# Four batch elements through each layer in one pass in place of two passes over pairs

## The chip, the cores and the metric

One core of a Trainium2 chip runs the kernel. The metric is device time in microseconds, the median of the runs of one program. The engines are TensorE (PE; its weight loads are PEld), VectorE (DVE), ScalarE (ACT), GpSimd (POOL) and SyncE (SP), which issues the transfers. Each has its own queue and works through it in order; semaphores tie them together.

## The reference, cut to what matters

The input `x` has 4 batch elements of 256 tokens x 128; each has a context of 512 tokens x 128. Eight layers follow, each `x = x + layer(layernorm(x))`, all in float32:

```
a0: attention, 16 heads of 64, over 512 context and 256 own tokens, masked
f0: mixture of 8 experts + 1 shared, hidden 256, silu(x W1) * (x W3), top 2 of 8
a1: attention, 16 heads of 8, over 512 context tokens, masked
f1: mixture of 8 experts + 1 shared, hidden 64, silu, top 2
a2: one head of 128, causal, over 256 context tokens
f2: mixture of 8 experts, hidden 512, gelu, top 2, with a layernorm behind it
a3: as a1, with biases and a mask per element
f3: mixture of 4 experts + 2 shared, hidden 512, relu, top 2
```

All experts are computed for all tokens and weighted by the routing, which is zero for experts not chosen. Batch elements don't meet: every layer of an element needs only its own layer before.

## The kernel before, in words

A loop of two iterations (`Fori(0, B // 2)` on every engine) takes two batch elements, r = 0 and 1, through all eight layers: `RUNS` is the list (a0,0), (a0,1), (f0,0), (f0,1), ... (f3,1), and every engine walks this list in its own program. What runs beside what is written out by hand: each phase is given the run that comes after it, and does that run's layernorm (`ready_spread`, `ready_normed`, `turn_x`, `ready_tokens`), routing (`route`, `ready_logits`, `ready_router`, `ready_weights`) and first products (`begin`) at fixed places in its own steps. At the end of an iteration the engines drain, SyncE (L405 to L450) waits for the stored output, clears the semaphores and sets the engines going again; the context, `x` and masks of the next two elements are loaded by `load_pair` (L345) during f3. The large weights of f0, f2 and f3 share one buffer `big` and are loaded in every iteration (`load_big`, L413). At the very start SyncE issues the ten loads of `load_pair`, then seven early weights (L335), then 70 small ones (L339).

In a0 one step is one pair of heads for 128 queries; the bias step is L1338 on VectorE. The mixtures add each expert's output on VectorE at L1658; in f1 to f3 the routing weights are turned and copied once for each element at L1664. a2 is a short chain that begins with the products of L855.

a1 and a3 (`attention`: TensorE L719, ScalarE L1073, VectorE L1405) run both elements as one pipeline of 2 x 16 pairs; a pair is two heads for 128 queries. In step p TensorE makes the scores of pair p (L733), VectorE adds the bias and takes the maximum twice (L1417), ScalarE takes the exponential twice (L1081); two steps later TensorE turns the probabilities (L749), VectorE and ScalarE copy half of them each (L1426, L1088), and after four pairs TensorE multiplies with the values (L776) and VectorE normalizes (L1435, L1436). Keys and queries of four heads at a time are "stacked": four products by TensorE (L608), one ScalarE step that writes a scaled part (L1150), one VectorE step that adds the other (L1505). For element 0 this is done at the start. For element 1 the eight stacks and the values go one at a time through PSUM bank 7, at steps written in a table:

```
        LATER = [(0, True), (1, True), (0, False), (1, False), (2, True), (2, False), (3, True), (3, False)]
        LATER_AT = dict(zip((4, 8, 9, 12, 13, 16, 17, 21), LATER))
        VALUES_AT = 20
```

where (2, True) is the keys of group 2 and (2, False) its queries. TensorE makes a stack at the end of its step p; ScalarE's part is the last thing of its step p; VectorE adds at step p + 1 behind its two bias steps, its copy and, at some steps, the normalization:

```
                    if p >= 2:
                        copy_turned(p - 2)
                    c, k = divmod(p - per - 2, per)
                    if c >= 0 and k == 3:
                        normalize(c)
                    if p - 1 in LATER_AT:
                        stacked(t, 1, *LATER_AT[p - 1])
```

Before the next stack TensorE waits for that addition. GpSimd masks the queries by head (L526). The finished output of element 0 is turned and multiplied at steps 24 and 25, in bank 7 too.

Of the kernel before, what the change touches and what calls it, by code (L numbers as in the profile page):

```python
# [22 lines left out]
P = 128  # L23
# [13 lines left out]
RUNS = [(t, r) for t in PHASES for r in range(2)]  # L37


def build(nc, a, out):  # L40
# [12 lines left out]
    with ExitStack() as ctx:  # L53
# [53 lines left out]
        ctxT = sb("ctxT", [P, 2, S2])  # L107
        kvT = sb("kvT", [P, KV0])
        xnT = sb("xnT", [P, 2, S])
        mask_u8 = sb("mask_u8", [P, 2, 2, S2], U8)  # L110
# [15 lines left out]
        bias3 = (bias0[:, 0:S2], vals[:, 5, 0:S2])  # L126
        vals_pad = vals[:, 0:2, :].rearrange("p a b -> p (a b)").rearrange("p (k h r) -> p k h r", k=CT, h=HEADS)
# [8 lines left out]
        on = sb("on", [P, NT, D])  # L136
# [20 lines left out]
        def sem(name):  # L157
# [6 lines left out]
        loaded = sem("loaded")  # L164
        go = {e: sem("go_" + e) for e in ("pe", "act", "dve", "pool")}

        names = ["bv_wide", "bv_out", "bo3", "stats", "rstd", "normed", "xT", "xnT", "x_done", "vals_zeroed", "four_times",
                 "big0_loaded", "big2_loaded", "big3_loaded", "dve_step", "pool_step", "stored", "ended"]
# [12 lines left out]
        nums = sorted(x.num for x in s.values())  # L181
        assert nums == list(range(nums[0], nums[0] + len(nums)))
# [41 lines left out]
        def before(t, r, name):  # L224
# [3 lines left out]
            return once * nth(t, r) + more * min(nth(t, r), 2)  # L228

        def since(t, r, name):  # L230

            if r == 0:
                return 0
            if t == "a2":
                return {"proj": 1 + NT, "scores": NT, "biased": NT, "exped": NT, "turned": NT, "pt_dve": NT,
                        "y": NT}.get(name, 1)
            if t[0] == "a":
                nj, nch, units = len(proj_jobs()), HEADS // ATT[t]["hpc"], HEADS * NT
                assert t == "a0"
# [3 lines left out]
                        "av": HEADS * NT // 2, "y": NT}.get(name, nch)  # L243
# [3 lines left out]
                    "r_act": 3 if t == "f1" else 1}.get(name, 1)  # L247
# [41 lines left out]
        def evicted(r, g, keys):  # L289

            if (r, g, keys) == (1, 3, False):
                return 18
# [37 lines left out]
        def _(sp):  # L330
# [81 lines left out]
            with sp.Fori(0, B // 2) as i:  # L412
# [35 lines left out]
                for e in go:  # L448
                    sp.sem_inc(go[e], 1)
# [1333 lines left out]
```

## Time and profile before

| | |
|---|---|
| median of 3 runs | 1256.06 us (1255.78 to 1257.5) |
| the profiled execution | 1251.4 us, of it the span from first to last instruction 1249.7 us |
| mean granted TensorE clock | 0.946 of full speed |
| busy share of the span | PE 85%, PEld 63%, DVE 62%, ACT 56%, POOL 8% |
| transfers | 32.68 MB, mean 26 GB/s |

The rows further down give times in us from the span's start. A row of one line of the kernel ("by line") gives the count, the duration in ns as least/median/most, and when the first and the last of them began; these are used as markers of where each element is. A row of the timeline has start, duration, engine, line, operation, output<-inputs, and in brackets the idle time of that engine before it with what ended it. "SPq" is SyncE's queue issuing a transfer.

### The profile page before, as it was taken

The page shows a single profiled execution, that of the slowest core. Times are in us where ns is not written, and L with a number is a line of the kernel's source. Part 1 is how long each engine was busy: PE and PEld are TensorE (multiplying, and loading weights), DVE is VectorE, ACT ScalarE, POOL GpSimd, SP SyncE. Part 2 cuts the span into 40 slices and gives each one's busy share as a digit, 9 for nine tenths or more (in the row PEclk, how much of TensorE's full clock was granted, in tenths as well). Part 3 has the DMA queues.
Part 4 walks back from the last instruction along what each step waited for, and adds up shares of the span by engine and source line. Part 5 has one row for each costly group of instructions (what it writes and reads, how often), then busy time and mean ns, then how long its engine had stood idle before and what let it go on. Part 6 is the DMA issues. An engine that isn't in the chain of part 4 may idle for free. (4 is left out here: it accounts for less than half of the span.)

```text
span 1249.7 us, 27425 instructions
## 1 busy us (share of the span) xinstructions
PE 1067.4 (85%) x10504; PEld 793.1 (63%) x10504; DVE 774.6 (62%) x2418; ACT 696.8 (56%) x1402; POOL 106.0 (8%) x181
## 2 busy tenths in 40 slices
PE   3989999997877897888959899999978779968888
PEld 1567577874455894456926665778745558934578
DVE  3586488558865436795235864875587754368932
ACT  1566377338763445784415663763487634457843
POOL 2000000101011201000000000001110112010000
PEclk9999999998897997799979999999988989978999
DMA  5500000013000003001040000000120000030010
GB/s 143 146 2 2 1 2 3 1 46 92 2 2 1 1 1 102 1 2 52 5 120 1 2 2 1 2 2 1 61 76 2 2 1 1 1 102 2 2 52 9
DMA packets 36340, 32.68 MB, mean 26 GB/s; under 512 B 6295, under 2 KB 28526, under 8 KB 36078
## 3 DMA queue, kind: packets, MB, share of 16 engines
q1 hardware_dynamic: 36206, 30.88, 8.5%
q8 instruction: 86, 1.41, 0.5%
q14 instruction: 48, 0.39, 0.1%
HBM read 30.35 MB, written 0.52 MB: 25 GB/s over the span
## 5 line engine op out<-in xcount | busy, mean ns | idle before, releaser
L1081 ACT ACTIVATE prob<-prob,negmax 128x512 f32<-128x512 f32 x256 | 171.5, 722 | 1.1
L921 PEld LDWEIGHTS ps<-big,keysT 128*128 128x128 f32 x1184 | 144.6, 192 | 8.2 <-DVE keysT L1648 4.4
L921 PE MATMUL ps<-big,keysT 128*128 128x128 f32 x1184 | 146.6, 276 | 2.8 <-DVE keysT L1648 2.7
L1338 DVE CUSTOM_DVE_ANT_0 prob<-ps,bias 128x768 f32<-128x768 f32 x128 | 121.3, 952 | 42.5 <-PE ps L648 42.2
L1417 DVE CUSTOM_DVE_ANT_0 prob<-ps,bias 128x512 f32<-128x512 f32 x192 | 124.6, 686 | 35.2 <-PE ps L733 33.5
L1212 ACT ACTIVATE keysT<-ps,bup_f 128x256 f32<-128x256 f32 x244 | 102.2, 478 | 57.3 <-PE ps L897 57.0
L1030 ACT ACTIVATE prob<-prob,negmax 128x768 f32<-128x768 f32 x128 | 120.0, 937 | 13.1 <-DVE negmax L1338 7.2
L897 PE MATMUL ps<-xnT,big 128*128 128x256 f32 x448 | 107.3, 384 | 5.0 <-ACT keysT L1212 5.0
L1658 DVE SCALAR_TENSOR_TENSOR tok<-ps,comb,tok 128x128 f32<-128x128 f32 x192 | 57.5, 344 | 81.5 <-PE ps L921 78.9
L749 PEld LDWEIGHTS ps<-ident,prob 64*128 64x128 f32 x2048 | 94.6, 151 | 17.3 <-issue 12.8
L648 PE MATMUL ps<-keysT,qm 64*128 64x512 f32 (+1 forms) x512 | 98.8, 502 | 7.5 <-DVE qm L1323 2.9
L685 PE MATMUL ps<-probT,vals 128*64 128x128 f32 x1536 | 98.0, 277 | 2.8 <-DVE probT L1346 2.8
L749 PE MATMUL ps<-ident,prob 64*128 64x64 f32 x2048 | 94.6, 235 | 6.5 <-ACT vals L1156 6.5
L1088 ACT COPY probT_heads<-ps 128x512 f32<-128x512 f32 x128 | 75.3, 588 | 36.6 <-PE ps L749 33.9
L1037 ACT COPY probT<-ps 128x384 f32<-128x384 f32 x128 | 61.3, 479 | 60.7 <-PE ps L661 59.9
L733 PE MATMUL ps<-kst,qst_m 64*128 64x512 f32 x256 | 70.2, 535 | 28.5 <-DVE negmax L1417 27.0
L897 PEld LDWEIGHTS ps<-xnT,big 128*128 128x128 f32 x448 | 81.6, 192 | 17.4 <-ACT keysT L1212 6.5
L1426 DVE COPY probT_heads<-ps 128x512 f32<-128x512 f32 x128 | 87.9, 687 | 1.5 <-PE ps L749 1.3
L685 PEld LDWEIGHTS ps<-probT,vals 128*64 128x64 f32 x1536 | 82.6, 137 | 7.3 <-DVE probT L1346 3.2
L733 PEld LDWEIGHTS ps<-kst,qst_m 64*128 64x128 f32 x256 | 28.3, 199 | 89.0 <-issue 84.0
L661 PEld LDWEIGHTS ps<-ident,prob 64*128 64x128 f32 x1536 | 65.0, 139 | 31.0 <-issue 17.2
L661 PE MATMUL ps<-ident,prob 64*128 64x64 f32 x1536 | 73.2, 226 | 12.8 <-DVE probT L1346 6.6
(190 smaller groups left out, 1596.3 us busy)
## 6 DMA issues: line engine op xcount, KB each, us to landing
big<-in_L_ffn_We_dram SPq DMA_DIRECT2D x4, 1024.0 KB, 7.4
big<-in_L_ffn_W_dram SPq DMA_DIRECT2D x4, 1024.0 KB, 7.8
big<-in_L_ffn_We_dram SPq DMA_DIRECT2D x16, 128.0 KB, 5.3
big<-in_L_ffn_rw_dram SPq DMA_DIRECT2D x2, 1024.0 KB, 5.5
big<-in_L_ffn_sw_dram SPq DMA_DIRECT2D x4, 512.0 KB, 8.4
tok<-in_ctx_dram SPq DMA_DIRECT2D x6, 256.0 KB, 3.2
ctxT<-in_ctxT_dram SPq DMA_DIRECT2D x6, 256.0 KB, 3.8
wkv<-in_L_xattn_Wkv_dram SPq DMA_DIRECT2D x1, 1024.0 KB, 7.3
```

The costliest lines, as they stand in the source:

```text
L648: x = mm(ps[:, 2 * j + bank, 0:hi - lo], qm[d, c, P * qt:P * qt + P], keysT[d, c, lo:hi], start=True, stop=True)
L661: x = tr(ps[:, 4 + g, 64 * k:64 * k + 64], prob[q, u % 4, P * k:P * k + P], ident[q, q])
L685: x = mm(ps[rows * j:rows * j + rows, 6, P * qt:P * qt + P], vals[:, k, 64 * h:64 * h + 64], probT[:, turned_at(2 * m + j) + k, :], start= ...
L733: mm(ps[:, j, :], qst_m[d, h, P * qt:P * qt + P], kst[d, c, :], start=True, stop=True) \
L749: m = tr(ps[:, 2 + 2 * (p % 2) + g, n:n + 64], prob6[q, (2 * p + j) % 6, P * k:P * k + P], ident[q, q])
L897: m = mm(ps[:, u % 4, 0:S], w_up[t][:, e, P * c:P * c + P], xnT[:, r, :], start=True, stop=True)
L921: m = mm(ps[:, 4 + n % 2, P * k:P * k + P], hT[:, u % 8 // 2, u % 2, P * k:P * k + P], w, start=(c == 0), stop=(c == nch - 1))
L1030: f(p, p, ACT.Exp, bias=negmax[:, u:u + 1], scale=-1.0, accum_out=lsum[:, h, qt:qt + 1]) \
L1081: f(p, p, ACT.Exp, bias=negmax[:, u % 32:u % 32 + 1], scale=-1.0).then_inc(s[t + "_exped"], 1)
L1212: f(h, ps[:, u % 4, 0:S], {"f1": ACT.Silu, "f2": ACT.Gelu, "f3": ACT.Relu}[t], bias=b_up[t][:, col:col + 1]).then_inc(s[t + "_act"], 1)
L1338: v.tensor_tensor_reduce(out=prob[:, u % 4, 0:nk], in0=sc, in1=bias0[:], scale=-scale, scalar=NEVER, op0=ALU.add, op1=ALU.min, accum_out=n ...
L1417: v.tensor_tensor_reduce(out=prob6[:, u % 6, :], in0=ps[:, u % 2, :], in1=bias, scale=-scale, scalar=NEVER, op0=ALU.add, op1=ALU.min, accu ...
```

## The change

The loop is gone: `RUNS` has four elements for each phase, so all four go through a layer before the next begins, and each weight is loaded once. `x` is loaded to its place for each element; the context buffers alternate (r % 2), as do the small per-element tiles `xnT`, `comb`, `gl` and `on`. Loads of elements 2 and 3, of their transposed contexts and of the masks of a3 stand on SyncE behind waits. a1 and a3 are one pipeline of 4 x 16 pairs each; the places of the eight stacks of an element are written relative to the element before, with the first keys at step 8 in place of 4, the queries of groups 0 and 1 together at step 9 in the two halves of bank 7, and VectorE's addition ahead of its copy and normalization. The output of the element before moves from steps 8 and 9 of an element to steps 10 and 11. The counts of all waits become multiples of r. The diff, cut to its core (of the last piece, VectorE's steps of a1 and a3, the removed lines are left out; the pieces before it are SyncE, GpSimd, TensorE and ScalarE in this order):

```diff
-RUNS = [(t, r) for t in PHASES for r in range(2)]
+ELEMENTS = 4
+RUNS = [(t, r) for t in PHASES for r in range(ELEMENTS)]
...
-        tok = sb("tok", [P, 2, CT + NT, D])
-        X = tok[:, :, CT:CT + NT, :]
-        xin = sb("xin", [P, 2, NT, D])
+        ctx_tok = sb("ctx_tok", [P, 2, CT, D])
+        X = sb("X", [P, ELEMENTS, NT, D])
...
-        LATER = [(0, True), (1, True), (0, False), (1, False), (2, True), (2, False), (3, True), (3, False)]
-        LATER_AT = dict(zip((4, 8, 9, 12, 13, 16, 17, 21), LATER))
+        LATER = [(0, True), (0, False), (1, False), (1, True), (2, True), (2, False), (3, True), (3, False)]
+        LATER_AT = (8, 9, 9, 12, 13, 16, 17, 21)
         VALUES_AT = 20
+        PAIRS = HEADS * NT // 2
+
+        def later_jobs(p):
+
+            return [(r, *job) for r in range(1, ELEMENTS) for at, job in zip(LATER_AT, LATER) if at == p - PAIRS * (r - 1)]
...
+        def last_of(r, g, keys):
+
+            return (1, False) if r and (g, keys) == (0, False) else (g, keys)
+
         def values_evicted(r):
 
-            return 17 if r else 9
+            return 9 * r + (8 if r else 9)
 
         def stacked_at(r, g, keys):
 
-            return stack_out(g, keys) if r == 0 else ps[:, 7, 0:S2 if keys else S]
+            if r == 0:
+                return stack_out(g, keys)
+            if keys:
+                return ps[:, 7, 0:S2]
+            return ps[:, 7, S:2 * S] if g == 1 else ps[:, 7, 0:S]
...
+            def load_element(r):
+
+                one = slice(r, r + 1)
+                for dst, src in (
+                        (X[:, r], a["x"][one].rearrange("o (t p) d -> p (o t) d", p=P)),
+                        (ctx_tok[:, r % 2], a["ctx_1024"][one].rearrange("o (t p) d -> p (o t) d", p=P)),
+                        (mask_u8[:, r, :], a["mask0"][one, :].broadcast_to([P, S2]))):
+                    sp.dma_start(dst, src).then_inc(loaded[r], 16)
+
+            def load_contextT(r):
+                sp.dma_start(ctxT[r], a["ctxT"][r:r + 1].rearrange("o d s -> d (o s)")).then_inc(ctxT_loaded, 16)
+
+            load_element(0)
             for j, n in enumerate(("g1", "b1", "g2", "b2")):
                 early(gb0[:, j:j + 1], col("L0_xattn_" + n))
             early(wkv0[:], a["L0_xattn_Wkv"])
             early(wq0[:], a["L0_xattn_Wq"])
             early(wo0[:], a["L0_xattn_Wout"].rearrange("(c p) o -> p c o", p=P))
+            load_element(1)
+            load_contextT(0)
+            load_contextT(1)
...
+            for r in (2, 3):
+
+                sp.wait_ge(s["normed"], before("a0", r - 2, "normed") + CT + NT)
+                load_element(r)
+
+            sp.wait_ge(s["x_done"], before("f0", 0, "x_done"))
+            for r in (2, 3):
+                load_contextT(r)
+            for r in range(ELEMENTS):
+                sp.dma_start(mask_u8[:, r, :], a["mask3"][r:r + 1, :].broadcast_to([P, S2])).then_inc(mask3_loaded, 16)
+
+            sp.wait_ge(s["x_done"], before("a1", 0, "x_done"))
+            for e in range(0, 8, 4):
+                load_big("big2_loaded", big_up[:, e:e + 4, :], a["L2_ffn_W1"][e:e + 4].rearrange("e d f -> d e f"))
+                load_big("big2_loaded", big_dn[:, e:e + 4], a["L2_ffn_W2"][e:e + 4].rearrange("e (c p) o -> p e c o", p=P))
+
+            sp.wait_ge(s["x_done"], before("a3", 0, "x_done"))
...
+            def masked_queries(t, r, lo, hi):
+
+                for h in range(lo, hi):
+                    pool.wait_ge(s[t + "_ev_dve"], added(r, h // 2, False))
+                    if r:
+                        pool.wait_ge(s[t + "_scores"], 2 * PAIRS * (r - 1) + 8 * (h // 2) + 8)
+                    nc.gpsimd.tensor_scalar(qst_m[:, h, :], qst[:, h // 2, :], lane32[:, h % 2:h % 2 + 1], 1.0,
+                                            ALU.mult, ALU.mult).then_inc(s[t + "_qm"], 1)
...
+                    first = HALF if r in (0, ELEMENTS - 1) else HALF - 2
+                    masked_queries(t, r, 0, first)
+                    ready_next(*RUNS[n + 1])
+                    masked_queries(t, r, first, HALF)
...
+                def later_projection(r, g, keys):
+
+                    if (g, keys) == (0, True):
+
+                        pe.wait_ge(s["xnT"], before(t, r, "xnT") + 1)
+                    elif (g, keys) == (3, False):
+
+                        pe.wait_ge(s[t + "_ev_act"], values_evicted(r))
+                    else:
+
+                        pe.wait_ge(s[t + "_ev_dve"], added(r, 0, True) if (g, keys) == (1, False) else added(r, g, keys) - 1)
+                    if (g, keys) == (1, True) and r >= 2:
+
+                        pe.wait_ge(s["x_done"], before(t, r - 2, "x_done") + NT)
+                    stack(t, r, g, keys)
...
+                    for job in later_jobs(p):
+                        later_projection(*job)
+                    if 1 <= r < ELEMENTS and i == VALUES_AT - PAIRS:
+
+                        pe.wait_ge(s[t + "_ev_dve"], added(r, 3, True))
+                        stack_values(t, r, 7)
+                    if 1 <= r < ELEMENTS and i == 10:
+                        if r < ELEMENTS - 1:
+
+                            pe.wait_ge(s[t + "_ev_dve"], added(r + 1, 1, False))
+                        turn_normalized(r - 1, 7)
+                    if 1 <= r < ELEMENTS and i == 11:
+                        outputs(r - 1, 7)
+                    if r < ELEMENTS - 1 and i == 6:
+
+                        pe.wait_ge(s[t + "_ev_dve"], added(r, 3, False))
+                        turn_x(t, r + 1)
+                    if r == ELEMENTS - 1 and i == 13:
+
+                        pe.wait_ge(s["x_done"], before(t, r, "x_done"))
                         turn_x(*after)
-                    if p == 32:
+                    if r == ELEMENTS - 1 and i == 15:
...
+                    for job in later_jobs(p):
+                        stacked(t, *job)
+                    if 1 <= r < ELEMENTS and i == VALUES_AT - PAIRS:
+
+                        act.wait_ge(s[t + "_av"], nch * r)
+                        values_out(t, r, 7)
+                    if 1 <= r < ELEMENTS and i == 10:
+                        copy_normalized(r - 1, 7)
+                    if r < ELEMENTS - 1 and i == 6:
+                        ready_tokens(t, r + 1)
...
+                for p in range(ELEMENTS * PAIRS + 2):
+                    r, i = divmod(p, PAIRS)
+                    if r < ELEMENTS:
                         add_bias(2 * p)
                         add_bias(2 * p + 1)
+                    if p < 2:
+                        for g, keys in EARLIER[4 + 2 * p:6 + 2 * p]:
+                            stacked(t, 0, g, keys)
+                    for job in later_jobs(p - 1):
+                        stacked(t, *job)
                     if p >= 2:
                         copy_turned(p - 2)
                     c, k = divmod(p - per - 2, per)
                     if c >= 0 and k == 3:
                         normalize(c)
+                    if 1 <= r < ELEMENTS and i == 2:
+                        add_output_bias(r - 1)
+                    if 1 <= r < ELEMENTS and i == 11:
+                        add_output(r - 1, 7)
+                    if r < ELEMENTS - 1 and i == 1:
+                        ready_spread(t, r + 1)
+                    if r < ELEMENTS - 1 and i == 3 and t == "a3":
+                        link(mask_bias(t, r + 1))
+                    if r < ELEMENTS - 1 and i == 4:
+                        ready_normed(t, r + 1)
+                    if r == ELEMENTS - 1 and i == 7:
                         ready_spread(*after)
+                    if r == ELEMENTS - 1 and i == 10:
                         ready_normed(*after)
+                    if r == ELEMENTS - 1 and i == 15:
                         ready_logits(*after)
+                    if p == ELEMENTS * PAIRS + 1 and after[0] != "f1":
```

## Rows read from the trace of the kernel before

**Rows 1.** By line, L1338: bias steps of a0, elements 0 and 1, second pass element 0

```profile
L1338 DVE CUSTOM_DVE_ANT_0 prob<-ps,bias x32: 924/951/959, 39.9 to 114.0; 128x768 f32<-128x768 f32 x32
L1338 DVE CUSTOM_DVE_ANT_0 prob<-ps,bias x32: 948/955/959, 142.8 to 213.5; 128x768 f32<-128x768 f32 x32
L1338 DVE CUSTOM_DVE_ANT_0 prob<-ps,bias x32: 924/952/959, 663.1 to 737.1; 128x768 f32<-128x768 f32 x32
```

**Rows 2.** By line, L1262: statistics of the next element, in f0

```profile
L1262 DVE BATCH_NORM_STATS2 stats<-tok x4: 274/280/285, 231.1 to 255.9; 128x6 f32<-128x128 f32 x4
```

**Rows 3.** By line, L1664: routing weights of f1, f2, f3, and f3 in pass two

```profile
L1664 DVE COPY combT<-ps x2: 405/405/405, 376.0 to 391.2; 9x256 f32<-9x256 f32 x2
L1664 DVE COPY combT<-ps x2: 404/404/405, 423.6 to 454.9; 8x256 f32<-8x256 f32 x2
L1664 DVE COPY combT<-ps x2: 401/403/405, 590.3 to 613.6; 6x256 f32<-6x256 f32 x2
L1664 DVE COPY combT<-ps x2: 401/403/405, 1209.2 to 1232.6; 6x256 f32<-6x256 f32 x2
```

**Rows 4.** By line, L855: first products of a2

```profile
L855 PE MATMUL ps<-ctxT,wq x4: 379/416/454, 399.9 to 407.4; 128*128 128x256 f32 x4
```

**Rows 5.** By line, L1417: a1 and a3 in pass one, a3 in pass two

```profile
L1417 DVE DVE_READ_ACCUMULATOR2_ANT negmax<- x64: 81/83/86, 280.8 to 358.9; 128x1 f32 x64
L1417 DVE DVE_READ_ACCUMULATOR2_ANT negmax<- x64: 81/83/86, 488.8 to 569.8; 128x1 f32 x64
L1417 DVE DVE_READ_ACCUMULATOR2_ANT negmax<- x64: 80/83/86, 1110.2 to 1188.8; 128x1 f32 x64
```

**Rows 6.** Timeline, SyncE and VectorE at the turn of the loop

```profile
633.03 9.30 SPq L414 DMA_DIRECT2D big<-in_L_ffn_We_dram  x10
633.56 0.43 DVE L1721 COPY tok<-xin 128x512 f32<-128x512 f32 x1 [5.88 <-DMA ctxT<-in_ctxT_dram]
```

**Rows 7.** Timeline, VectorE in f1

```profile
387.54 0.18 DVE L1605 TENSOR_TENSOR comb<-rt 128x16 f32<-128x16 f32 x1 [3.01 <-POOL rt L505]
```

**Rows 8.** Timeline, SyncE and VectorE at the start

```profile
8.63 0.44 SPq L335 DMA_DIRECT2D wo<-in_L_xattn_Wout_dram  x1
18.35 0.81 DVE L1308 TENSOR_SCALAR kvT<-ps,gb 128x512 f32<-128x512 f32 x1 [1.86 <-DMA wo<-in_L_xattn_Wout_dram]
```

**Rows 9.** Timeline, second half of the first a1

```profile
317.55 1.84 PE L776 MATMUL ps<-probT_heads,vals 128*32 128x256 f32 x16
319.86 0.69 DVE L1417 CUSTOM_DVE_ANT_0 prob<-ps,bias 128x512 f32<-128x512 f32 x1 [0.54 <-PE ps L733]
320.24 1.07 PE L776 MATMUL ps<-probT_heads,vals 128*32 128x256 f32 x16
321.82 0.69 DVE L1417 CUSTOM_DVE_ANT_0 prob<-ps,bias 128x512 f32<-128x512 f32 x1
...
325.00 0.69 DVE L1426 COPY probT_heads<-ps 128x512 f32<-128x512 f32 x1
325.98 0.41 DVE L1505 TENSOR_TENSOR qst<-ps,qst 128x256 fp32r<-128x256 f32 x1
326.45 1.94 PE L608 MATMUL ps<-ctxT,vals 128*32 128x512 f32 x8 [1.53 <-DVE qst L1505]
```

**Rows 10.** Stretches of a1: length, busy PE PEld DVE ACT POOL, clock, transfers

```profile
312.00:328.00 16.00, 12.11 (x150) 6.26 (x148) 11.68 (x33) 11.43 (x21) 1.87 (x4) 0.83 0.00 1
343.00:358.00 15.00, 11.50 (x185) 8.33 (x184) 14.75 (x46) 13.58 (x25) 0.94 (x2) 1.00 0.01 1
```

**Rows 11.** Groups by line, VectorE in the first a1; busy us, mean ns, idle

```profile
L1505 DVE TENSOR_TENSOR kst<-ps,kst 128x512 fp32r<-128x512 f32 x7 | 4.8, 685 | 0.2 <-ACT kst L1150 0.2
L1505 DVE TENSOR_TENSOR qst<-ps,qst 128x256 fp32r<-128x256 f32 x7 | 2.9, 414 | 0.0
L1436 DVE TENSOR_TENSOR on<-ps,linv 128x64 f32<-128x64 f32 x8 | 1.8, 224 | 0.3
L1435 DVE RECIPROCAL linv<-ps 128x8 f32<-128x8 f32 x8 | 1.6, 199 | 5.6 <-PE ps L758 5.6
```

More of the change, by code:

```diff
@@ L1074, in attention @@
                 hpc = ATT[t]["hpc"]
[L1075 removed]
+                per, nch = NT * hpc // 2, HEADS // hpc
                 def exps(u):
@@ new lines, in _ @@
+            ready_tokens(*RUNS[0])
+            for n, (t, r) in enumerate(RUNS):
+                after = RUNS[n + 1] if n + 1 < len(RUNS) else None
+                if t in ("a1", "a3") and r:
+                    continue
+                if t[0] == "f":
+                    mixture(t, r, after)
+                    continue
+                if t == "a2":
+                    act.wait_ge(s[t + "_proj"], since(t, r, "proj") + 1 + NT)
+                    nc.scalar.copy(vals[:, 2, 0:S], ps[:, 1, 0:S]).then_inc(s[t + "_ev_act"], 1)
+                    for qt in range(NT):
+                        act.wait_ge(s[t + "_biased"], since(t, r, "biased") + qt + 1)
+                        p = prob[:, qt, 0:S]
+                        f(p, p, ACT.Exp, bias=negmax[:, qt:qt + 1], scale=-1.0, accum_out=lsum[:, 0, qt:qt + 1]) \
+                            .then_inc(s[t + "_exped"], 1)
+                        if qt == 0:
+                            ready_tokens(*after)
+                    ready_router(*after)
+                elif t == "a0":
+                    evictions(r, proj_order(0))
+                    evictions(r, proj_order(1))
+                    attention_pairs(r, after)
+                else:
+                    for g, keys in EARLIER[0:6]:
+                        stacked(t, 0, g, keys)
+                    attention(t, RUNS[n + ELEMENTS])
@@ L1257, in link, with token_tiles, twice @@
                 dve.wait_ge(s["dve_step"], step[0])
-            def spread(src, lo, hi):
-                for k in range(lo, hi):
-                    ins = v.bn_stats(stats[:, k, :], src[:, k, :])
+            def token_tiles(t, r):
+                tiles = [(CT + k, X[:, r, k, :]) for k in range(NT)]
+                return [(k, ctx_tok[:, r % 2, k, :]) for k in range(CT)] + tiles if t == "a0" else tiles
+            def twice(lo):
+                return [(k, nrm[:, k, :]) for k in range(lo, CT + NT)]
@@ new lines, in _ @@
+            ready_spread(*RUNS[0])
+            ready_normed(*RUNS[0])
+            ready_context(*RUNS[0])
+            ready_normed_twice(*RUNS[0])
+            for n, (t, r) in enumerate(RUNS):
+                after = RUNS[n + 1] if n + 1 < len(RUNS) else None
+                if t in ("a1", "a3") and r:
+                    continue
+                dve.wait_ge(s["x_done"], before(t, r, "x_done"))
+                if t == "f0":
+                    dve.wait_ge(w_rest, N_REST)
+                if t[0] == "f":
+                    mixture(t, r, after)
+                    continue
+                if t == "a2":
+                    attention2(r, after)
+                    continue
+                if not (r and t[0] == "a"):
+                    start(t, r, 0)
+                start(t, r, 1)
+                if t == "a0":
+                    attention_pairs(r, after)
+                else:
+                    attention(t, RUNS[n + ELEMENTS])
```

498 lines of the change are left out of this document (176 added, 322 removed).

## The prediction

> **What bounds the kernel now.** I read the views in this order: the instructions of single lines, to find when the same step of each batch element starts; the timeline around the turn of the loop and inside the second attention; the groups by line; the stretches with busy times and granted clock. No engine is the bound all through: each phase has a limit of its own, so I made a ledger of time between markers, one marker per element and phase. The reader is to see two kinds of number in it.
>
> A *period* is the time from a marker of element 0 to the same marker of element 1 in one phase: a0 39.9 to 142.8, 102.9 us [rows 1]; f0 231.1 to 255.7 (the row's last start less 0.2 for the second tile), 24.6 [rows 2]; f1 15.2, f2 31.3, f3 23.3 [rows 3]; a2 399.9 to 407.1, 7.2 [rows 4]. Together 204.5. A *link* leads from the last element of a phase to the next phase: 88.3, 25.1, 17.1, 8.7, 16.5, 33.9 and 20.5 in the order of the phases, together 210.1 [rows 1 to 5]. The two head-by-head attentions a1 and a3 are pipelines over both elements, 32 pairs of steps each: 78.1 and 81.0 in the first pass, 78.6 for a3 in the second [rows 5]. The turn of the loop, f3's last marker to a0's first, is 613.6 to 663.1, 49.5 [rows 1, 3]. So the first pass is 39.9 + 204.5 + 210.1 + 159.1 = 613.6; the second runs 663.1 to 1232.6, 569.5, which is 4.2 less than the same ledger without the start; 2.4 of it lie in a3's pipeline, and half of the rest I take off, so a set of links is worth 209. The end is 1249.7 - 1232.6 = 17.1 [rows 3].
>
> **The change, part by part.** Of two passes over two elements it makes one over four: one set of links instead of two, three periods per phase instead of two, one pipeline per attention instead of two.
>
> *The turn* goes whole, -49.5. In it VectorE sat 5.88 us until the store, the semaphore clearing and the branch were through; the profile puts this down to a context load which SyncE issues while f3 runs, some 45 us earlier, so it can't have been that [rows 6]. What is late next is the ordinary a0 period, counted below.
>
> *Links*: one set goes, -209.
>
> *Periods*: one more of each, +204.5. For the middle elements I take the period of element 0, because the routing of the next element falls into it: in f1 VectorE waits 3.01 us for GpSimd's power before it can finish the element [rows 7]; only the last element is spared that. So f1 gets worse, and f0 and f3 gain nothing: what a link saves at the start of a mixture (its first products run beside the attention before) is paid by elements 1 to 3. An a0 followed by another a0 costs more too: its loop takes 74.1 (39.9 to 114.0) against 70.7 (142.8 to 213.5) where f0 follows [rows 1]. The second constants of f0 go as well; I cost them at nothing, since they lie beside the products of f0. If they were on the path, 1 us more would go.
>
> *Weights loaded once*: nothing. The reload is asked for at 633.03 within 9.30 us [rows 6], and f0 needs it some 200 us later; the loads of f2 and f3 have a whole attention as cover.
>
> *The start*: the first projections wait for the last of seven early weights, which is the 17th transfer of SyncE's queue, issued at 8.63; VectorE's first step that needs them starts at 18.35 [rows 8]. After the change it is the 10th, seven issues (0.44 us the row's own) and 1 MB earlier. Bounds: 0 (the queue still moves the 2 MB of weights) and 5; I take 4. Element 1's loads and the transposed context are pushed behind the early weights and in front of the 70 small ones, some 2.5 us on that queue; the small ones are first needed after 200 us. Loads of elements 2 and 3 stand on SyncE behind waits that end in a0, everything queued behind them is for f0 or later.
>
> *The pipelines*. A pair without other work takes 321.82 - 319.86 = 1.96 us [rows 9], 16 pairs 31.4; VectorE is what is full there (14.75 us busy of 15.00 [rows 10]). The mean pipeline of 79.2 is 31 x 1.96 = 60.8 plus 18.4, and this excess is what one later element costs: eight projections and the values that go one by one through bank 7, plus the first element's start. From now on there are three later elements per pipeline. For a middle one the excess X is bounded below by VectorE's own added work, 4 x 0.685 + 4 x 0.414 + 4 x (0.199 + 0.224) = 6.1 [rows 11], and above by 18.4. Rows 9 show what lies between: a query projection could have been added at 325.00, but VectorE first copied (0.69) and normalized, added at 325.98, and TensorE, which needs the bank, stood 1.53 us until 326.45. There are three such places per later element. The new order puts the addition ahead of copy and normalization, about 1.1 us each, 3.3 in all; two query projections now share the bank side by side. And next to these waits the granted clock is down: 0.83 over 312 to 328, 1.00 over 343 to 358 [rows 10]; a step of 16 products takes 1.84 at the lower level against 1.07 [rows 9]. I credit about 3 us for part of that going. X = 18.4 - 3.3 - 3 = 12, nearer the middle of the bounds than either end, so a middle element costs 43.4. Added waits: TensorE waits for the output of two elements back before the second key projection (behind it stand the scores of the next pair, for which VectorE and ScalarE wait), and for the last two additions before it turns the next tokens and the finished output. Each is bounded by 0 (the sum is made a step earlier) and 1.53; I leave them inside X. The masked queries and the root on GpSimd change places; both are wanted steps later, so nothing. A pipeline is then 79.2 - 3.3 + 2 x 43.4 = 162.7, two of them 325.4.
>
> **Sum.** 35.9 + 3 x 204.5 + 209 + 325.4 + 17.1 = 1200.9 us of span against 1249.7, so -48.8. The profiled execution itself took 1251.4, 1.7 more than its span and 4.7 less than the median of the runs, 1256.06; from the median the forecast is 1207 us.
>
> **A rule against it.** The rows show the clock at the lower level in just those stretches of a pipeline where bank 7 is handed on, and the change puts twice as many of these hand-overs into a pipeline. The Trainium skill, TensorE: Matmul & The Clock Gate, section "A second HAM failure mode: psum-queue depth-cycling", says that a kernel which cycled through PSUM banks idled so often in small steps that its clock swung between the two levels. By the rows alone the sum is 1207; by that rule it would be the last rival below.
>
> **Rivals.** *The clock stays up.* If the shorter waits no longer bring the lower level, X is near its low end, 8, and the last element saves 5: two pipelines of 79.2 - 5 + 2 x 39.4 = 153.0 give 1188. For it: between jobs the clock is 1.00. Against it: the waits don't vanish.
> *Bank 7 costs as before.* In a middle element the jobs of the next element meet the output of the one before, all in bank 7: X 17, nothing saved, pipelines of 79.2 + 2 x 48.4 = 176.0, which gives 1234. For it: six uses of the bank in six steps. Against it: the copy and the normalization are out of the way.
> *Slower.* The place is the middle of the two pipelines, the mechanism TensorE at 1.2 GHz throughout. It decides where a middle element takes more than 43.4 + 48.8 / 4 = 55.6 us. At the lower level TensorE, 77% busy in a quiet stretch (11.50 of 15.00 [rows 10]), needs 1.84 / 1.07 = 1.72 times as long, 1.32 x 31.4 = 41.4; four key projections of 1.94 [rows 9], four queries of half as many columns and the values add 13, three waits 4.6: 59 us, and 1207 + 2 x (79.2 + 118 - 162.7) = 1276. Against it: even in today's worst stretch the clock comes back.
>
> **Chances.** Forecast (1196 to 1220) 0.55, clock up 0.20, bank as before 0.18, slower 0.04, anything else 0.03 (a start without gain, periods of later elements that differ by a few us each). The range 1188 to 1230 takes in the forecast, most of the first rival and part of the second. A difference under 0.2%, 2.5 us, can't be told from none here. Faster 0.94, same 0.02, slower 0.04.
>
> **What would show it.** Right: first scores of a0 near 36 us; a0 elements 103 apart, f1 15, f2 31, f3 23; no idle VectorE of 5 us between elements; the additions of stacked keys right behind the second bias step; a1 from first to last pair about 162 with 42 to 45 per middle element, and fewer stretches of lower clock. Wrong: middle elements over 48, TensorE idle at the tenth to thirteenth pair of an element, or a mixture whose third element takes longer than its first.

## The result, and the profile after

The changed kernel takes 1198.93 us, the median of 4 runs (1197.67 to 1200.48), against 1255.92 for the kernel before on the same chip: 57.0 us less, a ratio of 0.9545 with a 95% interval of 0.9528 to 0.9561. The profiled execution took 1200.48 us, its span 1198.6 us, so span against span the change is worth 51.1 us. The two figures differ because the profiled execution of before stood 4.5 us under its median and that of after 1.6 us over its own.

The page of the kernel after: busy us, share of the span and instructions of each engine, and the granted clock of TensorE in 40 slices of 30 us, in tenths.

```profile
PE 1056.1 (88%) x10502; PEld 791.5 (66%) x10502; DVE 772.6 (64%) x2408; ACT 692.2 (58%) x1399; POOL 101.9 (9%) x177
PEclk9999999999999999998999987779998899998999
```

The transfers went from 32.68 to 20.18 MB. The clock's deepest dip is to be seen in slices 24 to 27, some 690 to 810 us: f1, a2 and the start of f2. Smaller ones lie in slice 19, the first element of a1, in 31 and 32, ahead of a3 and at its start, and in 37, the end of a3. The ledger is made from the same markers as before, by line (duration least/median/most in ns, start of the first and of the last):

```profile
L1363 DVE CUSTOM_DVE_ANT_0 prob<-ps,bias x32: 924/950/959, 34.1 to 108.2; 128x768 f32<-128x768 f32 x32
L1363 DVE CUSTOM_DVE_ANT_0 prob<-ps,bias x32: 924/950/959, 137.0 to 211.0; 128x768 f32<-128x768 f32 x32
L1291 DVE BATCH_NORM_STATS2 stats<-X x8: 275/280/286, 431.0 to 505.0; 128x6 f32<-128x128 f32 x8
L1442 DVE DVE_READ_ACCUMULATOR2_ANT negmax<- x128: 79/83/86, 530.0 to 685.4; 128x1 f32 x128
L1693 DVE COPY combT<-ps x4: 404/405/405, 702.3 to 750.1; 9x256 f32<-9x256 f32 x4
L877 PE MATMUL ps<-ctxT_two,wq x4: 379/466/613, 756.6 to 764.1; 128*128 128x256 f32 x4
L877 PE MATMUL ps<-vals,wq x4: 631/697/763, 773.7 to 784.4; 128*128 128x256 f32 x4
L1693 DVE COPY combT<-ps x4: 404/404/405, 804.5 to 898.5; 8x256 f32<-8x256 f32 x4
L1442 DVE DVE_READ_ACCUMULATOR2_ANT negmax<- x128: 79/83/86, 931.4 to 1091.1; 128x1 f32 x128
L1693 DVE COPY combT<-ps x4: 401/404/405, 1111.3 to 1182.4; 6x256 f32<-6x256 f32 x4
```

These answer [rows 1 to 5]. Three periods each, and the links between:

| | forecast, us | measured, us |
|---|---|---|
| start, to the first bias step of a0 | 35.9 | 34.1 |
| a0, three periods | 308.7 | 308.6 |
| f0 | 73.8 | 73.8 |
| a1 + a3, two pipelines | 325.4 | 155.4 + 159.7 = 315.1 |
| f1 | 45.6 | 14.6 + 16.9 + 16.3 = 47.8 |
| a2 | 21.6 | 7.2 + 9.9 + 10.2 = 27.3 |
| f2 | 93.9 | 94.0 |
| f3 | 69.9 | 71.1 |
| links | 209 | 210.7 |
| end | 17.1 | 16.2 |
| span | 1200.9 | 1198.6 |

Two lines are off by more than 2.5 us, in opposite directions: the pipelines by -10.3 and a2 by +5.7. f1 is off by +2.2. What follows is about these, the start and the weights.

The new order in a pipeline, VectorE's timeline in element 0 of a1 after: the stack's addition (L1532) stands right behind the second bias step (L1442), ahead of copy (L1451) and normalization (L1461, L1462). In [rows 9] it stood last.

```profile
572.61 0.69 DVE L1442 CUSTOM_DVE_ANT_0 prob<-ps,bias 128x512 f32<-128x512 f32 x1
573.22 0.08 DVE L1442 DVE_READ_ACCUMULATOR2_ANT negmax<- 128x1 f32 x1
573.22 0.42 DVE L1532 TENSOR_TENSOR qst<-ps,qst 128x256 fp32r<-128x256 f32 x1
573.56 0.68 DVE L1451 COPY probT_heads<-ps 128x512 f32<-128x512 f32 x1
574.16 0.20 DVE L1461 RECIPROCAL linv<-ps 128x8 f32<-128x8 f32 x1
```

Stretches of the kernel after: the first is element 0 of a1, the next two lie in the middle elements of a1 and a3, the other six are f1's second and third period, a2's three periods and the link from a2 to f2 (length, busy PE PEld DVE ACT POOL, granted clock, transfers).

```profile
530.00:570.00 40.00, 32.81 (x424) 20.29 (x418) 34.70 (x97) 33.65 (x58) 4.68 (x11) 0.83 0.25 75
...
610.00:650.00 40.00, 34.09 (x506) 20.57 (x504) 37.33 (x107) 34.98 (x64) 4.67 (x10) 1.00 0.01 2
971.00:1012.00 41.00, 34.13 (x506) 20.63 (x504) 38.23 (x108) 35.75 (x64) 4.67 (x10) 1.00 0.01 2
...
716.90:733.70 16.80, 13.80 (x62) 11.42 (x62) 8.62 (x41) 6.92 (x12) 3.84 (x3) 0.70 0.00 0
733.70:750.10 16.40, 13.75 (x61) 11.10 (x60) 8.66 (x42) 6.93 (x12) 3.84 (x3) 0.70 0.01 1
756.60:763.80 7.20, 4.59 (x24) 3.20 (x24) 4.34 (x18) 3.02 (x7) 0.94 (x2) 1.00 0.00 0
763.80:773.70 9.90, 7.82 (x24) 5.39 (x24) 4.38 (x18) 1.84 (x6) 0.94 (x2) 0.51 0.00 0
773.70:783.80 10.10, 8.04 (x23) 5.52 (x24) 4.29 (x18) 1.84 (x6) 0.94 (x2) 0.50 0.01 2
783.80:804.50 20.70, 19.56 (x94) 16.61 (x95) 9.48 (x48) 8.83 (x20) 4.78 (x5) 0.73 0.00 0
```

The reader is to see two opposite things. In the middle elements of the pipelines, where bank 7 is handed on, the clock is 1.00 and VectorE is busy 37.33 of 40.00 us. The low clock is not gone from the pipelines: element 0 of a1 is at 0.83, with 0.50 from 537 to 549 us, but that lies ahead of the first later stack (550.58); a3 has the like at its start and once more in its last element (0.66 over 1072 to 1082). In f1 and a2, which the change left alone but runs four times in a row, the clock is at 0.70 and 0.50, TensorE's 24 matmuls of an a2 element take 7.82 us in place of 4.59, and VectorE's work is the same (4.34 and 4.38).

### The profile page after: what moved, and what is told of

Its sections match the earlier page's. It is cut to its first block and busy times, and to the rows that moved or that the text cites. A ratio compares the mean times of both kernels' runs of the same rounds, so it can differ in the third digit from the quotient of the medians.

```text
span 1198.6 us, 27359 instructions
## 1 busy us (share of the span) xinstructions
PE 1056.1 (88%) x10502; PEld 791.5 (66%) x10502; DVE 772.6 (64%) x2408; ACT 692.2 (58%) x1399; POOL 101.9 (9%) x177
## 2 busy tenths in 40 slices
DMA packets 24576, 20.18 MB, mean 17 GB/s; under 512 B 5799, under 2 KB 20351, under 8 KB 24319
## 5 line engine op out<-in xcount | busy, mean ns | idle before, releaser
L1363 DVE CUSTOM_DVE_ANT_0 prob<-ps,bias 128x768 f32<-128x768 f32 x128 | 121.2, 952 | 43.4 <-PE ps L662 43.2
L1442 DVE CUSTOM_DVE_ANT_0 prob<-ps,bias 128x512 f32<-128x512 f32 x192 | 124.7, 687 | 17.3 <-PE ps L747 15.4
L1687 DVE SCALAR_TENSOR_TENSOR X<-ps,comb,X 128x128 f32<-128x128 f32 x192 | 57.3, 344 | 78.5 <-PE ps L943 76.1
L763 PE MATMUL ps<-ident,prob 64*128 64x64 f32 x2048 | 90.8, 229 | 3.2 <-ACT vals L1179 3.2
L747 PE MATMUL ps<-kst,qst_m 64*128 64x512 f32 x256 | 67.0, 510 | 25.4 <-DVE negmax L1442 24.6
L1451 DVE COPY probT_heads<-ps 128x512 f32<-128x512 f32 x128 | 87.5, 685 | 0.1
L675 PEld LDWEIGHTS ps<-ident,prob 64*128 64x128 f32 x1536 | 65.1, 139 | 31.7 <-issue 18.4
L675 PE MATMUL ps<-ident,prob 64*128 64x64 f32 x1536 | 73.2, 226 | 13.7 <-issue 7.1
L1371 DVE COPY probT<-ps 128x384 f32<-128x384 f32 x128 | 70.9, 554 | 17.2 <-PE ps L675 15.7
```

What stands on the lines that cost most here:

```text
L675: x = tr(ps[:, 4 + g, 64 * k:64 * k + 64], prob[q, u % 4, P * k:P * k + P], ident[q, q])
L763: m = tr(ps[:, 2 + 2 * (p % 2) + g, n:n + 64], prob6[q, (2 * p + j) % 6, P * k:P * k + P], ident[q, q])
L1363: v.tensor_tensor_reduce(out=prob[:, u % 4, 0:nk], in0=sc, in1=bias0[:], scale=-scale, scalar=NEVER, op0=ALU.add, op1=ALU.min, accum_out=n ...
L1442: v.tensor_tensor_reduce(out=prob6[:, u % 6, :], in0=ps[:, u % 2, :], in1=bias, scale=-scale, scalar=NEVER, op0=ALU.add, op1=ALU.min, accu ...
L1451: v.tensor_copy(turned_pair(p, 0), ps[:, 2 + 2 * (p % 2), :].rearrange("p (h k q) -> p h k q", h=2, q=64)) \
```

## The experiments

Theory: the pipelines shrank because VectorE's earlier addition frees TensorE, until VectorE's own work is the bound of a middle element; f1 and a2 grew because the granted clock fell there; the start moved by the order of transfers; the weights cost nothing. Times are medians beside the kernel before on the same chip, whose median was 1252.18 us for the first four kernels, 1253.15 for the next three and 1252.68 for the last two.

**The order undone.**

```diff
-                    for job in later_jobs(p - 1):
-                        stacked(t, *job)
                     if p >= 2:
                         copy_turned(p - 2)
                     c, k = divmod(p - per - 2, per)
                     if c >= 0 and k == 3:
                         normalize(c)
+                    for job in later_jobs(p - 1):
+                        stacked(t, *job)
```

> The kernel after, with one part undone: in a1 and a3 VectorE's addition for the stacks of the later elements stands again behind its copy and its normalization; all else is as after. Theory (the order carries the gain in the pipelines: TensorE waits for the addition at three places per later element, about 1.1 us each, and the granted clock falls beside these waits): six later elements in the two pipelines, 3.3 us of wait each and about as much for the clock, so 20 to 40 us longer, 1219 to 1239 against 1199 us, the middle elements of a1 and a3 43.5 to 46.5 us in place of 40.1 to 41.1. Rival (VectorE is full in the pipelines, and the same steps in another order take the same time): within 4 us of 1199, middle elements 40 to 41.5 us.

1222.34 us, ratio 0.978 (0.9729 to 0.983). The two pipelines became 169.8 and 171.2 us, 25.9 longer together, the middle elements 44.1 and 45.3 in a1, 46.7 and 45.2 in a3. By line, a1 and a3:

```profile
L1442 DVE DVE_READ_ACCUMULATOR2_ANT negmax<- x128: 81/83/86, 530.2 to 700.0; 128x1 f32 x128
...
L1442 DVE DVE_READ_ACCUMULATOR2_ANT negmax<- x128: 81/83/86, 941.8 to 1113.0; 128x1 f32 x128
```

What TensorE waited for in a1 (us in total, times, longest), first in the kernel after, then with the order undone; L622 is a later stack, L576 the turn of the next tokens, L815 that of the finished output:

```profile
PE ps L622 <- DVE kst L1532: 5.3, 6, 0.9
...
PE ps L622 <- DVE qst L1532: 1.7, 3, 0.6
...
PE ps L815 <- DVE qst L1532: 1.1, 2, 0.6
...
PE ps L576 <- DVE qst L1532: 0.8, 2, 0.4
```

```profile
PE ps L622 <- DVE kst L1532: 10.8, 6, 1.8
...
PE ps L622 <- DVE qst L1532: 4.6, 3, 1.5
...
PE ps L815 <- DVE qst L1532: 2.3, 2, 1.2
PE ps L576 <- DVE qst L1532: 2.0, 2, 1.0
```

The sums are 8.9 and 19.7 us, so 10.8 for three later elements, 3.6 each: the wait that the prediction put at 3.3. a1 grew by 14.4 us, 4.8 per later element (a3 by 3.8), which leaves 1.2 where 3 had been credited to the clock. The first middle element of a1 took its 44.1 us at clock 1.00, the other three middle elements of the two pipelines ran at 0.93 to 0.96, so most of the loss is waiting and not clock. VectorE is busy 37.4 us in that element as in after; what grew is its idle time, from 2.7 to 6.7 us. The part of the theory on the waits holds, and the rival falls: the order matters although VectorE does the same steps.

**The order alone, in the kernel before.**

```diff
                         add_bias(2 * p)
                         add_bias(2 * p + 1)
+                    if p - 1 in LATER_AT:
+                        stacked(t, 1, *LATER_AT[p - 1])
                     if p >= 2:
                         copy_turned(p - 2)
...
-                    if p - 1 in LATER_AT:
-                        stacked(t, 1, *LATER_AT[p - 1])
```

> The kernel before with only that one part of the change: VectorE's later additions ahead of its copy and its normalization; the loop, the places in the table and the single use of bank 7 stay. Theory (the order alone brings it): four pipelines with one later element each, 3.3 to 6.3 us each, so 13 to 25 us less, 1231 to 1243 against 1256 us. Rival (the gain needs the new places in the table and the shared bank too): within 5 us of 1256.

1233.93 us, ratio 0.9846 (0.9799 to 0.9893), 18 us less. The pipelines of the first pass, to be held against [rows 5]:

```profile
L1417 DVE DVE_READ_ACCUMULATOR2_ANT negmax<- x64: 79/83/85, 282.5 to 355.1; 128x1 f32 x64
...
L1417 DVE DVE_READ_ACCUMULATOR2_ANT negmax<- x64: 81/83/85, 484.8 to 559.9; 128x1 f32 x64
```

72.6 and 75.1, and 72.5 and 75.0 in the second pass: 73.8 in the mean against 79.1, so 5.3 us for each later element. Two lines of code in the old loop bring about a third of the whole change. The old table with the early addition is no worse than the new one: first and last element together take 72.6 and 75.1 here, 75.3 and 77.5 after. What of this is the shared half of bank 7 and the other places, and what the output that the change moved into these elements, was not separated.

**What bounds a middle element.** Two kernels, from the kernel after:

```diff
-        LATER_AT = (8, 9, 9, 12, 13, 16, 17, 21)
+        LATER_AT = (8, 9, 9, 12, 14, 16, 18, 21)
```

> The kernel after with two entries of its table moved by one step (LATER_AT 13 to 14 and 17 to 18), so that no two uses of bank 7 for stacks follow each other in neighbouring steps. Theory (the middle of the pipelines is bound by VectorE, not by hand-overs of bank 7): the middle elements stay at 40 to 41.2 us, the two pipelines together within 2 us of 315, the time within 4 us of 1199. Rival (the hand-overs still cost): middle elements 38.5 to 39.5 us, 5 to 10 us less in all.

```diff
                 dve.wait_ge(s[t + "_ev_act"], evicted(r, *last_of(r, g, keys)))
+                if r:
+                    dst, src = dst[:, 0:2], src[:, 0:2]
                 if t == "a3":
```

> The kernel after with VectorE's additions for the stacks of elements 1 to 3 cut to the first 2 columns (the other columns stay unadded); all waits and TensorE's and ScalarE's steps stay. Theory (VectorE is the bound of the pipelines' middle elements): four additions of 0.685 us and four of 0.41 shrink to 0.1 to 0.2 each, 3.0 to 3.6 us less per later element, middle elements of a1 36.5 to 37.2 in place of 40.1, about 18 to 22 us less in all. Rival (TensorE and its waits for bank 7 are the bound): middle elements lose under 1.5 us each, under 8 us in all.

The spaced table gave 1194.61 us, ratio 0.9519 (0.9485 to 0.9553), which overlaps that of after. Its middle elements take 39.9 in a1 and 41.0 in a3 against 40.1 and 41.1, its pipelines 313.6 together: next to nothing, so the neighbouring uses of bank 7 that this table separates cost next to nothing. Its text says that no two of them follow each other in neighbouring steps any more; those of steps 8 and 9 still do. The narrow addition, one run, gave 1176.97 us; its pipelines by line, and a stretch of its middle elements in a1:

```profile
L1442 DVE DVE_READ_ACCUMULATOR2_ANT negmax<- x128: 77/83/86, 530.3 to 676.6; 128x1 f32 x128
...
L1442 DVE DVE_READ_ACCUMULATOR2_ANT negmax<- x128: 80/83/88, 921.4 to 1069.2; 128x1 f32 x128
```

```profile
605.00:642.00 37.00, 34.17 (x506) 20.66 (x507) 34.35 (x107) 34.41 (x64) 4.67 (x10) 1.00 0.01 2
```

146.3 and 147.8, 21.0 less together, and middle elements of 37.1 and 37.0 in a1, 37.9 in a3: 3.0 to 3.2 us less, as much as the eight shortened steps of an element give. A shorter addition also hands bank 7 on earlier, so the time alone does not tell the two apart; VectorE's idle time does. TensorE's waits for the additions in the two middle elements of a1 fell from 6.5 to 2.0 us, and yet VectorE stands idle as long as before, 37.00 - 34.35 against 40.00 - 37.33, 2.7 us either way. Had these waits been the bound, that idle time would have shrunk with them. VectorE is the bound there.

**The clock in f1 and a2.** Products that nothing reads, where TensorE waits:

```diff
+            def warm(bank, n, cols=S):
+                for _ in range(n):
+                    mm(ps[:, bank, 0:cols], ident[:], wqkv["a1"][:, 0:cols // D, :].rearrange("p a b -> p (a b)"),
+                       start=True, stop=True)
...
                 for qt in range(NT):
+                    warm(1, 1, 128)
                     pe.wait_ge(s[t + "_exped"], since(t, r, "exped") + qt + 1)
...
+                if after[0] == "a2":
+                    warm(1, 2)
...
                 def down(g):
+                    if t == "f1" and r and g < 2:
+                        pe.wait_ge(s["f1_logit"], since(t, r, "logit") + 1)
+                        warm(7, (6, 3)[g])
...
+                if (t, r) == ("f2", ELEMENTS - 1):
+                    pe.wait_ge(s["xnT"], before("a3", 0, "xnT") + 1)
+                    warm(7, 10)
```

> The kernel after with products added that nothing reads (into bank 1 or 7 while it is free), at the places where TensorE waits in a2, in f1 and behind f2: one of 128 columns ahead of each turn of probabilities in a2 and two of 256 at the end of an a2 element, six and three of 256 ahead of the first two groups of an f1 element, ten of 256 behind the last f2 element. Theory (f1's and a2's elements grew because the granted clock fell to 1.2 GHz and stayed there through short waits): the clock stays at 1.00 in f1 and a2, the periods of f1 become 14.6 us each in place of 14.6, 16.9, 16.3, those of a2 7.2 each in place of 7.2, 9.9, 10.2, the link from a2 to f2 16.5 to 18 in place of 20.7: 10 to 14 us less, about 1185 to 1189 us. Rival (the elements grew for another reason, such as the wait for GpSimd's power or the place of the contexts of elements 2 and 3): the clock may rise but the periods stay, 1199 us or a few us more for the added products.

1183.34 us, ratio 0.9446 (0.9422 to 0.9471) against 0.9545 for the change. By line f1 (L1710) and a2's elements 0, 1 and 2, 3 (L883); below it the stretches of f1's second and third period, a2's first three and the link to f2:

```profile
L1710 DVE COPY combT<-ps x4: 405/405/405, 700.2 to 744.2; 9x256 f32<-9x256 f32 x4
...
L883 PE MATMUL ps<-ctxT_two,wq x4: 379/416/454, 750.6 to 758.1; 128*128 128x256 f32 x4
...
L883 PE MATMUL ps<-vals,wq x4: 379/416/454, 765.0 to 772.6; 128*128 128x256 f32 x4
```

```profile
715.00:729.60 14.60, 12.98 (x77) 10.73 (x76) 8.30 (x42) 6.81 (x12) 3.83 (x3) 1.00 0.00 1
729.60:744.20 14.60, 12.98 (x77) 10.73 (x76) 8.30 (x42) 6.81 (x12) 3.83 (x3) 1.00 0.00 1
750.60:757.80 7.20, 5.87 (x31) 4.30 (x31) 4.34 (x18) 3.02 (x7) 0.93 (x2) 1.00 0.01 2
757.80:765.00 7.20, 5.90 (x32) 4.31 (x31) 4.35 (x18) 1.73 (x6) 0.93 (x2) 1.00 0.00 0
765.00:772.30 7.30, 5.99 (x33) 4.38 (x32) 4.44 (x18) 1.73 (x6) 0.93 (x2) 1.00 0.00 1
772.30:788.80 16.50, 15.49 (x98) 13.74 (x99) 9.44 (x48) 8.42 (x20) 4.76 (x5) 1.00 0.01 1
```

TensorE issues more (77 matmuls in place of 62 in an f1 period, 31 to 33 in place of 24 in an a2 element), all of it for nothing, and each stretch is shorter: f1 44.0 in place of 47.8, a2 21.7 in place of 27.3, the link 16.5 in place of 20.7, together 13.6 us of the 16.2 by which the spans differ. VectorE's wait for GpSimd's power is still in f1, 3.01 us as in [rows 7], so it is not what made f1 grow.

To see whether a2's low clock is a legacy of f1, the same with the products in f1 alone (the edits at `down` only):

> The kernel after with the added products in f1 alone, none in a2 or behind f2. Theory (each phase loses its clock by its own waits): f1 periods 14.6 us each, while a2 still has periods of 9.8 to 10.2 us and a link to f2 of 20.3 to 20.8; about 1194 us. Rival (a2's low clock is carried over from f1's waits): a2 periods 7.2 each and a link of 16.5 as well, about 1185 us.

One run, 1196.03 us. f1, and a2's elements 0, 1 and 2, 3:

```profile
L1703 DVE COPY combT<-ps x4: 404/404/405, 701.8 to 745.7; 9x256 f32<-9x256 f32 x4
...
L883 PE MATMUL ps<-ctxT_two,wq x4: 379/454/489, 752.1 to 759.6; 128*128 128x256 f32 x4
...
L883 PE MATMUL ps<-vals,wq x4: 634/698/763, 769.1 to 779.8; 128*128 128x256 f32 x4
```

f1 periods of 14.7, 14.6 and 14.6, a2 periods of 7.2, 9.8 and 10.2 and a link of 20.8, although f1 ahead ran at 0.98. The kernel with the weights doubled, which follows, shows the reverse: its f1 ran at 0.75, and its three a2 periods took 7.2 us each at 1.00. So a2 does not inherit the low clock from f1.

**The weights.** Each load of f0's, f2's and f3's large weights is issued again behind the first (`load_big0` is the block of f0's loads; f3's are doubled as f2's are):

```diff
+            sp.wait_ge(s["big0_loaded"], N_BIG0)
+            load_big0()
...
+            for again in range(2):
+                sp.wait_ge(s["big2_loaded"], N_BIG * again) if again else None
                 for e in range(0, 8, 4):
...
-                        pe.wait_ge(s["big2_loaded"], N_BIG)
+                        pe.wait_ge(s["big2_loaded"], 2 * N_BIG)
```

> The kernel after with the large weights of f0, f2 and f3 each loaded twice, the second time behind the first, and TensorE waiting for the second. Theory (the loads lie under the attention ahead of each mixture, so loading once gains nothing): within 2.5 us of 1199, and no wait for weights ahead of the first products of f0, f2 and f3. Rival (the loads do cost, by their own time or by what they take from other transfers): over 5 us longer.

1196.55 us, ratio 0.9564 (0.9534 to 0.9594) with 31.06 MB moved. The interval overlaps that of after, the periods of f2 are the same 31.3 us and those of f3 within 0.1, and none of TensorE's waits in the trace is for a transfer: no cost shows. (Its profiled span, 1193.7 us, is below that of after mainly because its a2 ran at clock 1.00.) That each weight is now loaded once is worth nothing in time that these runs can show.

**The start.**

```diff
             load_element(0)
+            load_element(1)
+            load_contextT(0)
+            load_contextT(1)
...
             early(wo0[:], a["L0_xattn_Wout"].rearrange("(c p) o -> p c o", p=P))
-            load_element(1)
-            load_contextT(0)
-            load_contextT(1)
```

> The kernel after with the loads of element 1 and of the transposed contexts 0 and 1 issued again ahead of the seven early weights. Theory (the first scores wait for the last early weight, and the earlier place in SyncE's queue is the gain at the start): first bias step of a0 at 38 to 40 us in place of 34.1, everything behind it shifted by the same 4 to 6 us, and no other period changed. Rival (the earlier start has another cause, such as the missing set-up of a loop): it stays at 34 to 35 us.

1204.13 us, ratio 0.9612 (0.9596 to 0.9628). The first bias step of a0 starts at 39.9, as in the kernel before. VectorE's first step that needs the early weights starts at 17.73 (18.35 in [rows 8], 12.34 in after), having waited 6.50 us for them where after waits 1.20:

```profile
L1363 DVE CUSTOM_DVE_ANT_0 prob<-ps,bias x32: 922/950/958, 39.9 to 114.0; 128x768 f32<-128x768 f32 x32
```

```profile
17.73 0.81 DVE L1333 TENSOR_SCALAR kvT<-ps,gb 128x512 f32<-128x512 f32 x1 [6.50 <-DMA wo<-in_L_xattn_Wout_dram]
```

VectorE's very first step of the run stays at 5.2 us, as in after (9.96 in the kernel before). That it begins earlier is thus not the gain; the early weights are.

**Together.** The added products (13 behind f2), the spaced table, and a0's output weights, for which VectorE still waited 1.2 us at the start, taken out of the early ones:

```diff
-            early(wo0[:], a["L0_xattn_Wout"].rearrange("(c p) o -> p c o", p=P))
+            sp.dma_start(wo0[:], a["L0_xattn_Wout"].rearrange("(c p) o -> p c o", p=P)).then_inc(w_out, 16)
...
+                pe.wait_ge(w_out, 16)
                 pe.wait_ge(s["a0_oT"], since(t, r, "oT") + nch)
```

> The kernel after with the added products of e3_warm (thirteen in place of ten behind the last f2 element), the two moved entries of the table, and the output weights of a0 taken out of the seven early weights and waited for only ahead of a0's output. Theory (clock in f1 and a2; the table nearly nothing; VectorE waits 1.2 us for those weights at the start): the 1183 us of the added products less 0.5 to 1 for the table and about 1 for the start, 1180 to 1183 us; first bias step of a0 at 33 to 34. Rival (the added products were worth less and that run was a lucky one): 1190 to 1197 us.

1181.32 us (1181.0 to 1182.74), ratio 0.943 (0.9406 to 0.9455). The first bias step is at 32.6 (34.1 to 35.4 in the kernels with the change's own start), the pipelines take 153.7 and 160.1, f1 43.8, a2 21.6. It is faster than both kernels: by the ratios, which hold each against the kernel before on the same chip, 1.2% under the change. Its interval overlaps that of the added products alone, so what the other two edits add to them is not shown by the time.

## Why the prediction was right or wrong, step by step

- *The turn, the second set of links, three periods in place of two*: as forecast. a0, f0 and f2 came within 0.1 us of their lines, and the 5.88 us of [rows 6] have no counterpart. The sign "no idle VectorE of 5 us between elements" was put too strictly: 6.1 us behind a0, 5.4 behind a1 and 5.0 once per element of f2 and f3 are there, as they are in the kernel before (6.1, 5.6 and 5.0).
- *Weights loaded once: nothing*. Loading them twice shows no cost.
- *The start: 4 us*. The mechanism was right, as the earlier order of the transfers, put back, shows; its size was 4.5 to 5.8, for the first bias step stood between 34.1 and 35.4 in after and the six of its variants above that keep its start. The 4 was a little low.
- *"For the middle elements I take the period of element 0"* failed in f1 and a2, by 2.2 and 5.7 us, and 4.2 more in the link from a2 to f2. The copied period holds the steps but not the clock at which they run: the 7.2 us of a2 are those of clock 1.00, as after's first element shows, and the later elements did not run at it. The prediction had named a mixture whose third element takes longer than its first as a sign against it, and f1 is one; it looked for the clock in the pipelines only, where its rows showed it low. In the kernel before, f1's period stood at 0.84 already, and the link from f1 to a2 at 0.63: that link shrank from 8.7 to 6.5 us after, at 1.00, which is most of why the links together are only 1.7 over. f3's 1.2 us fit another cause, which no run tests: its only period in [rows 3] ends in the last element, which prepares no next one, and only the last of the three is as short (23.9, 23.9, 23.3).
- *X = 12 for a middle element* was 8.7 in a1 (40.1 - 31.4) and 9.7 in a3. Of the three numbers in 18.4 - 3.3 - 3, the wait was right in size (3.6 where the order is undone), though it is made of some four places per later element at 0.8 us each and not of three at 1.1. The order as a whole is worth 5.3 per later element in the kernel before, where 3.3 + 3 was credited. So 18.4 - 5.3 = 13.1 was left, and 3.4 to 4.4 of that is not paid by a middle element. By difference it belongs to the pipeline's start and end, which stood in the mean excess that I copied into each middle element; no run takes start and end apart. This is the term that was mis-sized: four middle elements at 43.4 in place of 40.1 to 41.1 are 11 us, while first and last elements came at 75.3 and 77.5 against 75.9.
- *The rival "the clock stays up"* was right of the middle elements (clock 1.00, X nearer its 8 than 12), but not of the whole pipelines: their 315.1 us lie about midway between its 306 and the forecast's 325.4, and its time knew nothing of f1 and a2. *"Bank 7 costs as before"* and *"slower"* fell: no middle element took over 41.1.
- *The rule*. In the middle elements of the pipelines the rows disagree with it: bank 7 is handed on all through them, and the clock is 1.00. The low clock that the pipelines keep at their start stands ahead of the first later stack. In a2 the clock fell to 0.50 with no wait of TensorE of 1.5 us or more in the element ahead of it or just before that. The Trainium skill, TensorE: Matmul & The Clock Gate, section "A second HAM failure mode: psum-queue depth-cycling", describes, of a kernel that cycles through PSUM banks, frequent short idles between groups of matmuls with which the clock swings between its two levels, at a cost in throughput. The trace of a2 agrees in the short idles and in the loss, but there the clock fell once and stayed low for some 31 us. The rule was weighed against the wrong phase.
- *The sum* came out 2.3 us off in the span because -10.3 in the pipelines met +9 in the periods and +1.7 in the links, with -1.8 at the start and -0.9 at the end. Two steps missed, the clock of the copied periods and the size of X, and their sizes happened to cancel: that the sum came so near is luck. The 8 us between 1207 and 1198.93 are mostly the two profiled executions' places beside their medians.

## What to carry to other kernels

A period copied from a trace holds only at the clock at which it was taken: when a chain of short steps with waits is to run more times in a row, price it at both levels, from rows at either. When an excess over the steady state is carried to more elements, split off what the start and the end pay once. And look for the small edit inside the large one: VectorE's two lines alone, in the old loop, were worth a third of it.

## What the runs showed of the hardware that was not expected

TensorE's clock fell in a2 with waits of under 1.5 us. The longest waits of TensorE around a2's first element, in the kernel after (us in total, times, longest); the first stands just ahead of the element:

```profile
PE ps L877 <- DVE X L1723: 1.4, 1, 1.4
PE ps L892 <- ACT prob L1254: 0.9, 2, 0.5
PE ps L877 <- DVE X L1576: 0.9, 1, 0.9
```

In f1 it fell behind a longer one, 2.81 us for ScalarE (granted clock 1.00 up to 712 us, 0.50 from 713).

Once low in a2, it stayed low through the other three elements and into the link to f2: clocks of 0.51, 0.50 and 0.73 over 9.9, 10.1 and 20.7 us, where 0.50 is the lower level (1.2 GHz), are 9.7 + 10.1 + 11.2 = 31 us at it. Which element it catches differs: a2's periods were 7.2, 9.9, 10.2 after, 7.2 three times with the weights doubled (with the low clock only in the link behind, which begins with a2's last element), and 7.2, 7.2, 9.8 with the start's order undone, though none of these edits touches a2. The runs do not show what sets the moment. They do show that these useless products, put where TensorE would wait, cost no time that shows, and that with them the same chain ran at 1.00.
